# Spacing the loads of the expert gates, and four tiles' shift of one mixture, in the last attention round

**Profile.** The page is one execution under the profiler, slowest core; times in us unless marked ns, Lnnn a source line. Parts: engine busy times, 40 slices in busy tenths (PEclk is TensorE's granted clock), DMA queues, the critical chain, the costliest instruction groups (busy, mean ns, idle before and its releaser), DMA issues. The chain is left out here.

```text
span 4566.7 us, 172950 instructions
## 1 busy us (share of the span) xinstructions
PE 4266.9 (93%) x78949; PEld 2396.8 (52%) x78950; DVE 1968.6 (43%) x4098; ACT 3229.5 (71%) x3613; POOL 490.8 (11%) x827
## 2 busy tenths in 40 slices
PE   5999999999989999997999999999999998888887
PEld 2555555555554444443555566666666664444442
DVE  4555443555446556653444543222222223333333
ACT  3787777777883333324888899999999996556650
POOL 1111111000000000000111111000000001111111
PEclk7999999999999999998999999999999999999997
DMA  5443333222223132323333343333333334344432
GB/s 131 120 120 105 104 90 111 79 70 70 77 68 56 50 76 62 73 63 68 98 103 111 116 117 107 97 100 95 97 98 96 96 98 95 91 91 98 99 86 50
DMA packets 183249, 414.97 MB, mean 91 GB/s; under 512 B 37664, under 2 KB 39730, under 8 KB 181932
## 3 DMA queue, kind: packets, MB, share of 16 engines
q1 hardware_dynamic: 132748, 255.94, 20.4%
q0 software_dynamic: 49760, 147.89, 13.2%
HBM read 283.11 MB, written 95.40 MB: 83 GB/s over the span
## 5 line engine op out<-in xcount | busy, mean ns | idle before, releaser
L1022 ACT ACTIVATE ring<-scores 128x1024 f32<-128x1024 f32 x3072 | 2892.2, 1032 | 721.0 <-PE scores L869 715.6
L869 PE MATMUL scores<-ops 96*32 96x256 bf16 (+1 forms) x49152 | 1931.7, 277 | 128.3 <-ACT ring L1022 66.2
L884 PE MATMUL acc<-ring,vop 128*32 128x256 f32 x24576 | 1900.7, 382 | 40.5 <-issue 40.2
L869 PEld LDWEIGHTS scores<-ops 96*32 96x32 bf16 (+1 forms) x49152 | 1088.4, 96 | 1259.6 <-ACT ring L1022 955.9
L884 PEld LDWEIGHTS acc<-ring,vop 128*32 128x32 f32 x24576 | 725.8, 112 | 54.5 <-issue 39.9
L1420 DVE STREAM_TRANSPOSE tq<-acc 128x512 f32<-128x512 f32 x192 | 137.3, 715 | 981.4 <-PE acc L884 901.1
L1046 ACT ACTIVATE ring<-scores,spare 128x512 f32<-128x512 f32 x256 | 175.0, 687 | 493.3 <-PE scores L678 493.1
L678 PE MATMUL scores<-att,weights 128*128 128x512 f32 x1024 | 462.3, 594 | 6.8 <-DVE ring L1503 5.9
L678 PEld LDWEIGHTS scores<-att,weights 128*128 128x128 f32 x1024 | 192.4, 190 | 249.2 <-issue 239.5
L1503 DVE SCALAR_TENSOR_TENSOR ring<-scores,spare,ring 128x512 f32<-128x512 f32 x256 | 190.1, 750 | 282.9 <-ACT ring L1046 282.6
L580 POOL DMA_DIRECT2D att<-anorm x320 | 159.8, 505 | 1260.6 <-DVE anorm L1429 1257.2
(11 more groups left out here) (275 smaller groups left out, 2527.6 us busy)
## 6 DMA issues: line engine op xcount, KB each, us to landing
ops<-qp_scratch SPq DMA_DIRECT2D x672, 128.0 KB
ops<-kp_scratch SPq DMA_DIRECT2D x480, 128.0 KB
qp_scratch<-q_parts POOLq DMA_DIRECT2D x96, 384.0 KB, 4.0
ops<-gate_scratch SPq DMA_DIRECT2D x128, 256.0 KB
weights<-weight_scratch POOLq DMA_DIRECT2D x120, 256.0 KB, 8.9
val_scratch<-vst POOLq DMA_DIRECT2D x96, 256.0 KB, 4.4
vop<-val_scratch SPq DMA_DIRECT2D x48, 512.0 KB
vop<-ktok_scratch SPq DMA_DIRECT2D x48, 512.0 KB
```

The source lines that it names most:

```text
L869: ins = pe.matmul(into[c:c + 32, j * QW:(j + 1) * QW], k_op[g][0:K, j, kt * 128 + c:kt * 128 + c + 32], q_op[g][0:K, j, qq * QW:(qq + 1) * ...
L884: ins = pe.matmul(acc[hf][32 * j:32 * j + 2 * D, lo:lo + QW], v_op[g][:, kt, j, :], ring[:, w % RINGS, j * QW:(j + 1) * QW], start=(kt == ...
L1022: act.activation(vtile[:] if item is None else ring[:, w % RINGS, :], scores[n % 2][:], ACT.Exp, scale=ROUND_SCALE[r]).then_inc(probs_read ...
```

**Old kernel.**

- median of 3 runs: 4563.9 us (4551.13 to 4565.79)
- profiled execution: 4568.42 us, span 4566.7 us
- mean granted clock of TensorE: 0.975
- TensorE matmul busy: 4266.9 us (93%)
- ScalarE busy: 3229.5 us (71%)
- VectorE busy: 1968.6 us (43%)
- GpSimd busy: 490.8 us (11%)
- 3747 to 3821 us: TensorE busy, clock: 67.83 of 74 us, 0.95
- 3969 to 4043 us: TensorE busy, clock: 63.24 of 74 us, 0.93
- 4339 to 4413 us: TensorE busy, clock: 62.95 of 74 us, 0.94

**Reference program.**

```python
x = _L0_conv_ref(x, ...)     # group norm, 8-head attention over 1024 positions, projection, residual
x = _L1_conv_ref(x, ...)     # + sin(coordinates)
t = _to_tokens(x)
t = t + _L2_attn_ref(_ln_t(t), ...)   # attention masked by hash buckets
t = t + _L2_ffn_ref(_ln_t(t), ...)    # 8 experts, top 2
t = t + _L3_attn_ref(_ln_t(t), ...)   # queries updated 3 times, then attention
t = t + _L3_ffn_ref(_ln_t(t), ...)    # the last mixture
x = _from_tokens(t, x)

def _L3_ffn_ref(x, Ins_tk, gate_w, expert_w, expert_b, gamma_w, beta_w, rmod_w):
    ...
    logits = xf @ gate_w + router_gamma
    probs = jax.nn.softmax(logits.astype(jnp.float32), axis=-1)
    rw, sel = jax.lax.top_k(probs, TOP_K)
    combine = jnp.sum(jax.nn.one_hot(sel, E, dtype=rw.dtype) * rw[..., None], axis=1)
    gam = jnp.mean(ins @ gamma_w.T, axis=0)
    bet = jnp.einsum('nh,ehd->ed', ins, beta_w) / N_I
    eo = jnp.einsum('nl,eld->end', xf, expert_w) + expert_b[:, None, :]
    mod = gam[:, None, None] * eo + bet[:, None, :]
    out = jnp.einsum('ne,end->nd', combine, mod)
```

**Modification.** Two sets of eight loads and one mixture get other tile numbers. The odd chunk's loads stood at tiles 12 to 19 and stand at 12, 15, ... 33; its mixture started at tile 35 and starts at 39. The even chunk's loads stood at tiles 46 to 53 and stand at 48, 50, ... 62; its mixture stays at tile 1 of the next batch. The drains, the `ff` stages (from tiles 18 and 39) and what follows the last batch keep their places.

```diff
                 c = 2 * (b - 2)
                 put_fe(here, 1, c)
                 for e in range(E):
-                    here.setdefault(12 + e, []).append(("fl", c + 1, f"load{e}"))
-                put_fe(here, 35, c + 1)
+                    here.setdefault(12 + 3 * e, []).append(("fl", c + 1, f"load{e}"))
+                put_fe(here, 39, c + 1)
             for h in range(2):
                 put(here, 18 + 21 * h, "ff", 2 * (b - 1) + h, FF_STEPS)
             for e in range(E):
-                here.setdefault(46 + e, []).append(("fl", 2 * (b - 1), f"load{e}"))
+                here.setdefault(48 + 2 * e, []).append(("fl", 2 * (b - 1), f"load{e}"))
```

**Estimate beforehand.** The prediction took the order of TensorE's instructions to set the time in the last round of attention. Its terms, 17 + 7 - 6 = 18 us saved, gave 4546 us, with a range of 4528 to 4567 us.

**After the run.** New time over old: 0.991, so faster.

The change makes the kernel faster: 4523.31 us median (4515.86 to 4528.76, 5 runs) against 4565.79 us (4551.13 to 4569.87, 5 runs), ratio 0.991 with a 95% interval of 0.9893 to 0.9927.

The account below looks back on a forecast made before the run.

Parts of the forecast that it names:

- The wait behind the drain: Odd chunk's mixture at tile 35: TensorE idles 2.87 us in each of six batches; moving to 39 saves 17 us.
- What follows the wait: Products after the odd chunk's first gated tile: no term in the sum, which counts only the 17 us of waiting.
- The even chunk's burst: Even chunk's eight loads behind the output store: full DMA queues hold up TensorE's instructions; a smaller burst gives back 7 us.
- the even chunk's half of 38 us: TensorE's waits with no shown releaser sum to 38 us; the even half gives back a third of its share.
- The late pair: Last two even loads, behind tile 59's gate store: first multiply delays the last drain about 0.8 us in seven batches, 6 us.
- The forecast's way to a slower kernel: Late pair lands in 8.9 us or longer: drain and products slip 4 to 5 us in seven batches; 4579 us, slower 0.11.
- The odd chunk's loads: GpSimd, eight loads from tile 12: tile numbers don't pace them, their place behind an output store stays, so nothing changes.

**Why the gain was right in direction and more than twice the size.**

A tile is one step of attention, about 1 us of TensorE; a mixture is the eight expert products of one chunk of 512 tokens, each behind a multiply by the gates on VectorE, and a drain is VectorE's work of taking finished attention off PSUM. The tables behind these sums add up the six batches of the last round that hold both mixtures.

The main cause of the measured gain is the place of the odd chunk's mixture, four tiles later, and not the spacing of the loads. With the mixture moved alone the kernel took 0.9907 of the time before (95% 0.9893 to 0.9922), as much as the whole change gained (0.991); with the loads alone it took 0.9999 (0.9987 to 1.0011).

**The wait behind the drain: right, with its size.** The prediction said that at tile 35 the first gated tile comes behind VectorE's drain of tile 34, so that TensorE idles 2.87 us in each of six batches, and that the move takes away 17 us. After the change TensorE doesn't wait there in any of the six. With the mixture left at its tile and only its first two multiplies put ahead of the drain, the kernel gained 21 us (ratio 0.9951), and with the mixture one tile later besides, the rest of the wait was gone: from 31.3 us per batch, the length of tiles 36 to 50 before where the clock stayed full, to 28.3 us. That is 3.0 us per batch, 18 us in six.

**What follows the wait: the step that failed.** The sum of the forecast took the 17 us of waiting for the whole worth of the mixture's move, and so put what follows the wait at nothing. Tiles 36 to 50 gave 32.4 us (198.1 to 165.7 us in six batches). Two terms were missing. First, with the wait TensorE's granted clock fell from 1.0 to 0.5 (2.4 to 1.2 GHz) in four of the six batches, for 3.4 to 6.8 us each, starting between 0.8 us ahead of the wait's end and 1.5 us behind it. A pair of products took 2.08 us there instead of 1.13. Tiles 36 to 50 took 34.2, 33.5, 32.9 and 34.9 us in these four batches and 31.3 us in the two without a fall, 10.3 us in all, some 1 us of it with other falls in these tiles; with the multiplies put ahead of the drain, 23.4 us of half clock in these tiles became 1.1. The Trainium skill has this in "TensorE: Matmul & The Clock Gate", section "HAM oscillation — how this bites in real kernels": idle gaps lower the clock for the work behind them. The trace agrees that a wait is followed by a half clock; in two of the six batches the same 2.87 us was not. These 10 us are the high end: in two more kernels with the wait in place (only the loads renumbered, and loads without traffic) the fall came in two and in three of the six batches and cost 5 to 6 us. Second, a product now lies in the tile in which ScalarE is busy with the norm and costs no time there; net of what other shared tiles give back, this was 0.7 us per batch (28.3 to 27.6), 4 us in all. So 18 + 10 + 4 is the 32 us; the first two terms were shown by runs, the last is read from tiles in the traces and too small to show in a kernel's time.

**The even chunk's burst: right in kind, too small, and credited to the wrong half of the change.** The prediction read TensorE's standstills of up to 5.8 us with no shown releaser, 8 to 19 us behind the start of a burst of eight 256 KB loads, as instructions held up by the full DMA queues, and gave back 7 us for a smaller burst, a third of the even chunk's half of 38 us. That the traffic is the cause was shown: with the same instructions and only one partition's row loaded, 43 us of these waits in six batches became none and the kernel took 0.9833 of the time, 74 us less. There tiles 50 to 64, behind the even chunk's burst, were 37.0 us shorter: the even half was mis-sized, as the 38 us left out the standstills at two other lines (9 us) and all that follows a standstill. A third of 37 is 12. The change gained 11.3 us in tiles 50 to 64. But that comes with the mixture's place as well: its output store moves from tile 45 to 49 and so behind loads 0 to 2 of the old numbering, which splits the burst in three and five. With the mixture moved alone these tiles gained 12.2 us; with all eight loads put behind the store again they were 16 us longer and the kernel took 0.9943. So the new numbers of the loads added nothing that shows: one ahead, five behind, two late (0.991 of the time) is no better than three ahead and five behind (0.9907).

**The late pair: right in kind and near in size.** The prediction charged 6 us in seven batches, as the last two loads follow the gate store of tile 59 and the first multiply holds up the drain behind it. It happens in six: behind the last batch the drain still comes first. Tiles 0 to 12 became 4.7 us longer (126.5 to 131.2). In the profile VectorE waited 43.5 us for these loads, but TensorE paid only the 4.7. The forecast's way to a slower kernel, a late pair that takes 8.9 us or more to land and costs 4 to 5 us per batch, did not come: the second load of each pair landed 4.4 to 7.9 us after its issue. With the loads changed alone the same pair cost 12.8 us. There the drain started straight behind the late multiply in all six batches, so all of the delay reached it; after the change it did so in three, and in the others it waited 0.3 to 2.0 us more for TensorE, which was late itself. That this is the whole difference was not shown.

**The odd chunk's loads: right.** The prediction said that numbers three tiles apart don't pace them. They stayed one burst of eight in 4.33 us, and no other step of GpSimd stands between their first and last tile, so that their new numbers leave the order of instructions as it was.

**What stays open.** Tiles 12 to 36, where nothing was changed in order, took 7.9 us less after the change, and 3.5 to 6.9 us less in the other kernels with the full loads. The kernel before was profiled once, in an execution of 4568.42 us, where the median of 17 of its runs was 4557.73 us and they spread over 21 us (4548.65 to 4569.96). So the sums over the traces overstate the gain by some 10 us: these 7.9 us, and the high end of the clock's part above, may be the one execution's luck. The terms that have a cause, 32.4 + 11.3 - 4.7 = 39 us, come near the 42 us of the medians.

**What to carry to other kernels.**

A wait of TensorE is worth its length plus the half clock that comes with it: here 3 us of wait brought 1 to 2 us more per batch on average. When work is placed by slot numbers on engines that run on semaphores alone, a number fixes an order and not a time; ask what each step moves past (here an output store past three loads), and compare the order of instructions before and after, ahead of crediting the spacing. Put the first multiply of a chain ahead of a long operation on its engine, or well behind it, and let products fall where another engine holds the tile up anyway.

**What the runs showed of the hardware.**

Bursts of DMA traffic stop TensorE although no data of it is waited for. In the kernel before, eight loads of 256 KB were issued within 4.3 us, beside operand loads of the next batch, and 8 to 19 us behind the start of such a burst TensorE stood still for 1.3 to 5.8 us, 14 times in the last round; with the broadcast left out, never. The view of the DMA queues of the kernel before from 4010 to 4030 us, in which one of these standstills lies (4021.0 to 4026.6 us), shows the engines' busy share in tenths by half a microsecond, and the instruction queue with three packets of 16 KB:

```profile
DMA  9989499989988989999999899989999756220000
...
q0 software_dynamic: 601, 1.94, 54.9%
q1 hardware_dynamic: 606, 1.27, 27.5%
q8 instruction: 3, 0.05, 1.2%
```

The DMA engines are some 90% busy until 1 us before the standstill ends. No row names the instruction queue as what TensorE waited for, but the times of its packets in the traces do. Four standstills of the kernel before, in us:

```
TensorE stands still    last 16 KB packet landed    from there to TensorE's start
3798.36 to 3802.16      3800.64                     1.52
3908.96 to 3914.72      3913.33                     1.39
4020.95 to 4026.65      4025.09                     1.56
4382.78 to 4387.60      4386.16                     1.44
```

All 92 standstills of over 1 us with no shown releaser, in the last round of the seven traces with the full loads, end 1.1 to 1.9 us after such a packet has landed, though one lands only every 7.8 us on average. Without the bursts' traffic the same packets, counted from the first of the program, had landed 2.6 to 6.0 us ahead of the instructions that stood still before. The packets are late because they start late, not because they take longer: their median is 1.1 us with the traffic and without. So what TensorE waits for is its instructions, and beside full queues they come late. The Trainium skill, "Runtime: NRT & Kernel Launch", section "Instruction fetch mechanics", says that each engine's sequencer fetches its next instructions in blocks of 16 KiB over a DMA queue of its own, and calls the cost of passing from one block to the next "mostly hidden". The packets of that size agree; that the cost is hidden does not hold here while the queues are full: 46 us in 14 standstills.

The bursts cost more than their standstills. With their traffic gone the kernel took 74 us less, and the waits that vanished in batches 2 to 7 were 43 us; half clock there fell from 81.9 to 17.1 us. Work that takes these 65 us at half the clock takes 32 us at the full one, an estimate, and 43 + 32 is about the 74.
